# Routing pass: another order of the work on all engines, spreads one chunk ahead, ranks from two matmuls

### What is the reference?

```python
t = t + _L1_attn_ref(_ln_t(t), w_qkv, w_proj, b_proj, temperature)   # diagonal masked out
t = t + _L1_ffn_ref(_ln_t(t), router_w, w1, b1, w2, b2)
# _L1_ffn_ref:
n = _ln_t(t)                                        # mean and variance over 256 channels
probs = softmax(n @ router_w.T)                     # 8 experts
rw, re = top_k(probs, 2); rw = rw / rw.sum(-1)
out = n + sum over e of combine[:, e] * (gelu(n @ w1[e] + b1[e]) @ w2[e] + b2[e])
```

### Which lines change?

VectorE, ScalarE and TensorE run their pieces in another order. `spread_sums` and `spread_shift` and ScalarE's first logarithm and inverse are done for chunk c + 1 (`after`) in the stage of chunk c, and `dr` and `mr`, which they read, are loaded by a `load_rows` of its own. The running counts `seen` are kept for each of the four tiles of a chunk: VectorE adds them up tile by tile, and the ranks of all four tiles come from two matmuls of 32 columns.

```diff
@@ SyncE
-            def load_inputs(c):
+            def load_rows(c):
                 j, b, cc = c % 2, c // CPB, c % CPB
                 sp.dma_start(dr[:, j], ...
                 sp.dma_start(mr[:, j], ...
+
+            def load_inputs(c):
...
             for c in range(2, NCH):
+                sp.wait_ge(shift_spread, KT * (c - 1))
+                load_rows(c)
                 sp.wait_ge(t2_ready, KT * (c - 1))
                 load_inputs(c)
@@ ScalarE
-            def stage(c, b, g):
+            def stage(c, b, g, after):
                 if c is not None:
-                    log_and_inverse(c)
+                    own_log(c)
                 if g is not None:
                     copy_rows(g)
                     gate_exp(g)
                 if b is not None:
                     square(b)
                 if c is not None:
-                    own_log(c)
+                    own_exp(c)
+                if after is not None:
+                    log(after)
                 if b is not None:
                     rstd(b)
-                if c is not None:
-                    own_exp(c)
+                if after is not None:
+                    inverse(after)
@@ VectorE, mark_experts
                 v.tensor_tensor(both[:], pick[:, g, 0], pick[:, g, 1], ALU.add).then_inc(both_ready, 1)
+                dve.wait_ge(both_ready, g + 1)
+                for tt in range(TT):
+                    v.tensor_tensor(seen[:, g % 2, tt + 1], seen[:, g % 2, tt], both[:, tt], ALU.add).then_inc(seen_ready, 1)
+                    dve.wait_ge(seen_ready, (TT + 1) * g + tt + 2)
+                v.tensor_copy(seen[:, (g + 1) % 2, 0], seen[:, g % 2, TT]).then_inc(seen_ready, 1)
@@ VectorE, shares
-                dve.wait_ge(both_ready, g + 1)
-                v.tensor_reduce(tally[:], both[:].rearrange("p t e -> p e t"), AX.X, ALU.add).then_inc(tally_ready, 1)
...
-                dve.wait_ge(tally_ready, g + 1)
-                v.tensor_tensor(seen[:, (g + 1) % 2], seen[:, g % 2], tally[:], ALU.add).then_inc(seen_ready, 1)
@@ VectorE
-            def stage(c, b, g):
+            def stage(c, b, g, after):
+                if c is not None:
+                    log_sum(c)
+                    normed_others(c)
+                    own_less_sum(c)
+                    own_less_others(c)
                 if b is not None:
                     residual(b)
-                if c is not None:
-                    log_sum(c)
                 if g is not None:
                     pick_experts(g)
                 if c is not None:
-                    own_less_sum(c)
+                    own_below(c)
                 if b is not None:
                     subtract_mean(b)
-                if c is not None:
-                    own_below(c)
                 if g is not None:
                     mark_experts(g)
                 if c is not None:
-                    normed_others(c)
+                    own_total(c)
                 if g is not None:
                     shares(g)
                     add_segment(g)
-                if c is not None:
-                    own_less_others(c)
-                if g is not None:
                     take_places(g)
                 if c is not None:
-                    own_total(c)
+                    times_share(c)
+                    plus_others(c)
                 if b is not None:
                     times_rstd(b)
-                if c is not None:
-                    times_share(c)
-                if b is not None:
                     add_normed(b)
-                if c is not None:
-                    plus_others(c)
@@ TensorE
             def ranks(g):
...
-                for tt in range(TT):
-                    dst = ps_g[:, (TT + tt) * E_:(TT + tt + 1) * E_]
-                    t.matmul(dst, tri[:], both[:, tt], start=True, stop=False)
-                    for before in range(tt):
-                        t.matmul(dst, count[:], both[:, before], start=False, stop=False)
-                    ins = t.matmul(dst, count[:], seen[:, g % 2], start=False, stop=True)
-                ins.then_inc(ranks_ready, 1)
-
-            def stage(c, b, g):
+                dst = ps_g[:, TT * E_:2 * TT * E_]
+                t.matmul(dst, tri[:], both[:].rearrange("p t e -> p (t e)"), start=True, stop=False)
+                t.matmul(dst, count[:], seen[:, g % 2, 0:TT].rearrange("p t e -> p (t e)"), start=False, stop=True)\
+                    .then_inc(ranks_ready, 1)
+
+            def stage(c, b, g, after):
+                if b is not None:
+                    project(b)
                 if g is not None:
                     logits(g)
-                if c is not None:
-                    spread_sums(c)
-                if b is not None:
-                    project(b)
-                if c is not None:
-                    spread_shift(c)
-                if g is not None:
                     turn_rows(g)
                 if b is not None:
                     mean(b)
+                if after is not None:
+                    spread_sums(after)
                 if g is not None:
                     ranks(g)
                 if b is not None:
                     variance(b)
+                if after is not None:
+                    spread_shift(after)
```

More of the change, by code:

```diff
@@ L1504, in route_layer @@
     both = sb("both", [P, TT, E_])
-    tally = sb("tally", [P, E_])
-    seen = sb("seen", [P, 2, E_])
+    seen = sb("seen", [P, 2, TT + 1, E_])
     rank = sb("rank", [P, TT, E_])
@@ L1563, in route_layer @@
     both_ready = sem("both_ready")
-    tally_ready = sem("tally_ready")
     seen_ready = sem("seen_ready")
@@ L1584, in stages @@
         for i in range(NCH + 2):
-            body(i if i < NCH else None, i - 1 if 1 <= i <= NCH else None, i - 2 if i >= 2 else None)
+            body(i if i < NCH else None, i - 1 if 1 <= i <= NCH else None, i - 2 if i >= 2 else None,
+                 i + 1 if i + 1 < NCH else None)
     with nc.Block() as block:
@@ L1593, in load_inputs @@
                 sp.dma_start(mr[:, j], att["shift_parts"][b, cc].rearrange("n h s t -> (n h s) t")).then_inc(rows_loaded[j], 16)
+            def load_inputs(c):
+                j, b, cc = c % 2, c // CPB, c % CPB
                 sp.dma_start(own[:, j], att["own_score"][c]).then_inc(own_loaded[j], 16)
@@ L1600, in _ @@
                 sp.dma_start(dst, src).then_inc(w_loaded, 16)
+            load_rows(0)
             load_inputs(0)
+            load_rows(1)
             load_inputs(1)
@@ L1623, in _, with log @@
             s = nc.scalar
-            def log_and_inverse(c):
+            def log(c):
                 act.wait_ge(sums_spread, KT * (c + 1))
@@ L1628, in log_and_inverse, with inverse @@
                     act.wait_ge(lse_ready, c)
+                s.activation(lnd[:], ps_a[:], ACT.Ln).then_inc(log_ready, 1)
+            def inverse(c):
+                act.wait_ge(log_ready, c + 1)
+                if c:
                     act.wait_ge(nb_ready, c)
-                s.activation(lnd[:], ps_a[:], ACT.Ln).then_inc(log_ready, 1)
-                act.wait_ge(log_ready, c + 1)
                 s.activation(inv[:], lnd[:], ACT.Exp, scale=-1.0).then_inc(inv_ready, 1)
@@ L1680, in stage @@
                 if c is not None:
-                    own_log(c)
+                    own_exp(c)
+                if after is not None:
+                    log(after)
                 if b is not None:
                     rstd(b)
-                if c is not None:
-                    own_exp(c)
+                if after is not None:
+                    inverse(after)
             s.preload_act_table_set("natural_log_exp_and_others")
             act.wait_ge(set_up, 2)
+            log(0)
+            inverse(0)
             stages(stage)
@@ L1966, in ranks @@
                 pe.wait_ge(both_ready, g + 1)
-                pe.wait_ge(seen_ready, g + 1)
+                pe.wait_ge(seen_ready, (TT + 1) * (g + 1))
                 pe.wait_ge(lg_copied, g + 1)
-                for tt in range(TT):
-                    dst = ps_g[:, (TT + tt) * E_:(TT + tt + 1) * E_]
-                    t.matmul(dst, tri[:], both[:, tt], start=True, stop=False)
-                    for before in range(tt):
-                        t.matmul(dst, count[:], both[:, before], start=False, stop=False)
-                    ins = t.matmul(dst, count[:], seen[:, g % 2], start=False, stop=True)
-                ins.then_inc(ranks_ready, 1)
-            def stage(c, b, g):
+                dst = ps_g[:, TT * E_:2 * TT * E_]
[5 more added lines that the diff above has]
+                    project(b)
                 if g is not None:
                     logits(g)
-                if c is not None:
-                    spread_sums(c)
-                if b is not None:
-                    project(b)
-                if c is not None:
-                    spread_shift(c)
-                if g is not None:
                     turn_rows(g)
```

(8 more changed lines are left out.)

### What did one profiled run look like?

How to read it: one execution, slowest core, us unless ns; L and a number is a source line. 1 busy time by engine, 2 the same in 40 slices (tenths; PEclk the granted TensorE clock), 3 DMA queues, 4 the chain that set the end, 5 groups by cost and what they waited for, 6 DMA issues and landing times. The chain is left out here.

```text
span 6996.2 us, 189373 instructions
## 1 busy us (share of the span) xinstructions
PE 6273.7 (90%) x70396; PEld 3713.7 (53%) x70396; DVE 5545.6 (79%) x8020; ACT 3817.1 (55%) x4278; POOL 3960.8 (57%) x2298
## 2 busy tenths in 40 slices
PE   4888888988887989999999999999999999787894
PEld 1333333333333435666666666666666666444684
DVE  5999999999997458888888888888888888555332
ACT  3555554555553435667676666666766676333120
POOL 1656656656654005767677676776767677233217
PEclk9998999999998988999999999999999999766897
DMA  2222222222222660010100101010010100422344
GB/s 90 79 76 77 79 77 76 82 73 76 83 74 78 186 179 9 11 39 9 41 9 18 32 9 39 11 33 17 16 33 11 39 9 23 145 98 93 122 130 144
DMA packets 239555, 441.80 MB, mean 63 GB/s; under 512 B 36012, under 2 KB 149584, under 8 KB 238147
## 3 DMA queue, kind: packets, MB, share of 16 engines
q1 hardware_dynamic: 226370, 396.23, 17.8%
q0 software_dynamic: 12288, 33.57, 1.4%
HBM read 311.89 MB, written 117.78 MB: 61 GB/s over the span
## 5 line engine op out<-in xcount | busy, mean ns | idle before, releaser
L1249 DVE TENSOR_REDUCE at_mx<-at_ps_m 128x1 f32<-128x512 f32 x4184 | 2784.9, 691 | 519.4 <-PE at_ps_m L1340 436.2
L1239 ACT ACTIVATE at_ex<-at_ps_s,score_scale 128x1024 f32<-128x1024 f32 x2048 | 2276.1, 1114 | 1124.0 <-PE at_ps_s L1366 839.9
L1212 POOL TENSOR_TENSOR at_es<-at_ex 128x1024 f32<-128x1024 f32 x960 | 2281.3, 2378 | 936.2 <-ACT at_ex L1239 933.2
L1340 PE MATMUL at_ps_m<-at_k_max,at_q 96*32 96x512 f16 x16736 | 1814.7, 387 | 27.3 <-DVE at_identm L1276 17.3
L584 POOL TENSOR_TENSOR l_st<-l_st,l_bcb 128x1024 f32<-128x1024 f32 x512 | 1203.9, 2351 | 883.7 <-DVE l_last L485 567.0
L1366 PE MATMUL at_ps_s<-at_q,at_k_main 99*32 99x512 f16 x16392 | 1360.0, 381 | 23.0 <-issue 23.0
L1382 PE MATMUL at_ps_o<-at_ex,at_v 128*32 128x256 f32 x16384 | 1326.6, 381 | 13.1 <-issue 13.1
L507 DVE TENSOR_TENSOR_SCAN l_st<-l_dec,l_last,l_psd 128x512 f32<-128x512 f32 x1024 | 1249.2, 1259 | 1.5 <-ACT l_dec L392 1.3
L674 PE MATMUL l_psy<-l_st,l_ident 128*128 128x512 f32 x2064 | 1005.5, 636 | 231.5 <-POOL l_st L584 230.5
L674 PEld LDWEIGHTS l_psy<-l_st,l_ident 128*128 128x128 f32 x2064 | 409.4, 203 | 807.1 <-issue 490.1
L1340 PEld LDWEIGHTS at_ps_m<-at_k_max,at_q 96*32 96x32 f16 x16736 | 605.5, 95 | 357.9 <-DVE at_mx L1249 64.9
(11 more groups left out here) (262 smaller groups left out, 5440.5 us busy)
## 6 DMA issues: line engine op xcount, KB each, us to landing
l_bcb<-bc_rows SPq DMA_DIRECT2D x259, 512.0 KB, 3.7
at_v<-v_rows SPq DMA_DIRECT2D x36, 512.0 KB, 4.4
et_xt<-x_sorted SPq DMA_DIRECT2D x72, 256.0 KB, 2.8
y_sorted<-et_yo SPq DMA_DIRECT2D x72, 256.0 KB, 2.1
v_rows<-qkv_vt SPq DMA_DIRECT2D x64, 256.0 KB, 2.9
at_k_max<-k_parts SPq DMA_DIRECT2D x108, 128.0 KB, 2.8
at_k_main<-k_parts SPq DMA_DIRECT2D x108, 128.0 KB, 2.8
at_q<-q_parts SPq DMA_DIRECT2D x198, 64.0 KB, 2.0
```

The lines of the kernel that those rows point to most:

```text
L1212: g.tensor_tensor(es[:, i % ES], ex[:, e], ex[:, e + 1], ALU.add).then_inc(es_ready, 1)
L1239: nc.scalar.activation(ex[:, k % EX], ps_s[:, k % 2], ACT.Exp, scale=scale_col).then_inc(ex_ready, 1)
L1249: v.tensor_reduce(mx[:, par, u // (2 * QT), u % (2 * QT):u % (2 * QT) + 1], ps_m[:, slot % BANKS], AX.X, ALU.max)\
L1340: ins = t.matmul(ps_m[rows, slot % BANKS], q_st[c % QB][0:3 * HD, s, q * P + rows.start:q * P + rows.stop], k_max[:, s, kc * T:(kc + 1) * ...
```

### What were the times without the change?

| | |
|---|---|
| time before, median of 3 | 6994.47 us (6991.35 to 6995.05) |
| profiled execution, its own time | 6998.04 us |
| span of the profiled execution | 6996.2 us |
| granted TensorE clock, whole span | 0.931 |
| busy share: TensorE / VectorE / ScalarE / GpSimd | 90% / 79% / 55% / 57% |

### What did the forecast say?

It took handoffs between engines, none full, to set the 30.2 us chunk period; closing two VectorE waits gives 18.8 us, with lockstep loss 21 us, saving 9.2 us on 15 to 16 chunks, about 143 us: 6851 us, range 6815 to 6895.

### Did it help?

| | before | after |
|---|---|---|
| time, median of 4 | 6994.76 us (6991.35 to 6996.18) | 6828.57 us (6827.05 to 6829.57) |
| profiled execution, its own time | 6998.04 us | 6828.95 us |
| span of the profiled execution | 6996.2 us | 6827.1 us |
| routing pass in it, from the first memset of `rt_zeros` to the writing of `tile_at` | 522.8 us | 353.9 us |
| period of a chunk, from the first to the last of 16 subtractions of the mean, by 15 | 30.5 us | 19.9 us |

A forecast was written before the change was run, and what follows sets the result against it.

The forecast's parts named there:

- No engine was full and handoffs set the period: Routing pass: of a chunk's 30.2 us VectorE is busy 16.4 and TensorE 23.7, so handoffs set the period.
- The projection wait closes and a little comes back before the mean: VectorE's wait for the projection, 8.2 us a chunk, should close, a little returning before the logits or the mean.
- four operations of the next chunk: Four full-width VectorE operations of the next chunk, some 5 us, to do while TensorE runs the projection.
- two more behind plus_others: times_rstd and add_normed on VectorE, moved behind plus_others, cover 2.4 us more of the projection wait.
- The spreads and the logarithm leave the head of the stage: The spreads and the logarithm no longer stand at the head of a chunk's stage; no size given.
- The ranks from 28 TensorE instructions to four: Ranks go from 28 TensorE instructions a chunk to four; VectorE's 4.0 us wait for them falls below 1 us.
- 0.8 us a chunk for five small operations: VectorE pays some 0.8 us a chunk for five small dependent additions and copies.
- The sum, 18.8 us plus 2 us lost: VectorE needs 30.2 - 8.2 - 4.0 + 0.8 = 18.8 us a chunk; lockstep with TensorE loses some 2: 21 us.
- The upper end of the range: 6895 us, from a floor of 24.5 us a chunk if TensorE's clock sinks.
- TensorE about 19 us at the present clock: TensorE, less 4 to 5 us of ranks, needs about 19 us a chunk at the present clock, 0.69.
- Slower if the inputs land late: Inputs asked for after the residual land too late, over 31 us a chunk: 7010 us; slower given 0.02.

### Why was the prediction right, and which of its steps missed?

The main cause: in the old order VectorE stood 8.2 us a chunk for the projection, and the new order closed that wait, from 130.6 to 1.1 us over the pass. The order alone, with the old ranks, took 6888.86 us against 6996.47 us, 108 of the 166 us gained; the new ranks alone took 6935.68 us, 61 us. The order's part hangs on the spreads one chunk ahead: with these put back into their own stage, and VectorE's order left as changed, the kernel took 6937.27 us against 6997.92 us, which is the gain of the ranks alone.

- No engine was full and handoffs set the period: right. In eight traces the length of the pass is VectorE's own work plus its waits for other engines, to within 14 us.
- The projection wait closes and a little comes back before the mean: right. 1.1 us are left of 130.6, and 20.5 us came up before the mean.
- It closes because the projection starts first and VectorE has four operations of the next chunk, some 5 us, to do meanwhile, and two more behind plus_others: here the weight given to the four missed. With the residual back ahead of the four the kernel took 6839.04 us, against 6828.57 us for the change: VectorE then waits 1.4 us a chunk for the projection and no longer 1.3 us for the mean, so most of the 8.2 us had closed without the four. By an estimate from that trace, 2.7 us come from the projection's start, 0.6 us behind the end of plus_others and no longer 3.3 us, 2.4 us from the two operations that run meanwhile, and 1.2 us from what is left of the wait for rs (the reciprocal deviation from ScalarE), which now falls into the same time: 6.3 of 6.8 us. With the two operations put back ahead of plus_others, and the four as the only cover, the kernel took 6867.07 us; 0.9 us a chunk of the projection wait came back, and the largest part of the loss was the wait for rs, 39.7 us in place of 14.2. So either cover closes most of the wait, and the four were not the ones it hung on.
- The spreads and the logarithm leave the head of the stage: right, but the prediction gave this one sentence and no price. With the spreads put back, log_sum, the first of the four, waited 104.9 us in place of 12.5, and the granted clock was 0.64 in place of 0.81.
- The ranks from 28 TensorE instructions to four, the wait below 1 us a chunk: right, 64.3 to 1.8 us. One pair of its instructions followed the other by 0.22 us with 8 columns and by 0.21 us with 32, so the number of matmuls was the price. The Trainium skill, TensorE: Matmul & The Clock Gate, section Back-to-back issue gap, gives one cycle count, about 60, for 1 to 64 columns. The trace agrees that 8 and 32 columns cost the same, but not on the size: 0.11 us an instruction here, against about 25 ns there.
- 0.8 us a chunk for five small operations: right. Their busy time is 10.8 and 2.7 us over the pass, 0.84 us a chunk, and the length of the pass less VectorE's waits grew by some 14 us with the new ranks, 0.9 us a chunk.
- The sum, 18.8 us plus 2 us lost, rounded to 21 us a chunk: 19.9 us was measured. The loss was close: VectorE works 104.77 of 120 us, 17.4 us of the 19.9, and waits 2.5. But the 18.8 us still held VectorE's old wait for rs, 30.9 us or 1.9 us a chunk, so that wait was counted beside the 2 us that stand for waits of this kind. About 1.1 us on 16 chunks is 18 of the 22 us between 6851 and 6828.57 us. The upper end of the range does not follow from its 24.5 us: 5.7 us saved on 15.5 chunks leave 6906 us, and 6895 us was stated.
- TensorE about 19 us at the present clock: too little for that clock. With the new ranks in the old order it worked 91.48 of 120 us, 20.5 us of a period of 26.9, at 0.70; in the changed kernel the same matmuls take 100.56 of 120 us, 16.7 us a chunk, at 0.81. The rise comes with the denser order: 0.79 with the order alone, 0.70 with the ranks alone. It helps, and how much is not separated; that it is not what closes the projection wait is shown by the kernel with times_rstd and add_normed put back ahead of plus_others, whose projection instructions took 903 ns as against 906 before, and whose wait was 15.1 us in place of 130.6. Idle matmuls that brought the old order to 0.81 gave 49 us (6947.84 us), but there too the projection stayed slow, at 855 ns. The Trainium skill, TensorE: Matmul & The Clock Gate, section What's actually happening, says that "the default state is throttled, and activity releases the throttle". This run agrees, 0.69 to 0.81 by added matmuls alone.
- Slower if the inputs land late: did not come about. In the timeline, a chunk's own scores are asked for at 6183.0 and first read at 6199.6, 16.6 us later, and VectorE has no idle time before that read.

What stays open is how much of the spreads' part is their place and how much the clock that sinks with them, and what they would cost in their own stage if VectorE ran the residual ahead of log_sum again.

### What carries over to other kernels?

Sum up the waits of the engine with the most work by what ended them; what is left of the stage when they are taken away is the floor of any reordering, and no wait may be left in that floor and counted again as a loss. When an engine is given work to cover a wait, ask what that work itself waits for: here the four operations could stand ahead of the residual because their inputs were made a stage ahead, and with the spreads put back into their own stage the pass was 106.7 us longer. A clock averaged over a stretch is not that of the instruction that is waited for: with idle matmuls the mean rose to 0.81 and the projection hardly ran faster. A matmul of 8 columns cost as much as one of 32 here, so a few running sums on VectorE, 0.8 us a chunk, could replace twelve of fourteen matmuls.

### What did the runs show of the hardware?

In the same 120 us stretch TensorE's granted clock was 0.81 in the changed kernel and 0.64 with the same matmuls and the spreads put back; idle matmuls alone took the old order from 0.69 to 0.81, while the projection's instructions went only from 906 to 855 ns. It also changes within a stage: in the changed kernel the mean's four instructions of 512 columns took 3.68 us behind an idle time of 3.16 us, and the four of the spreads right behind them 1.98 us; in the kernel before it was the other way round, 1.88 us for the mean and 3.78 us for the spreads.
